# An LSTM cell's update as one scan along the free axis, with VectorE's wide work behind it

### What is the reference?

```python
def step(carry, xw_t):                      # third layer, 512 steps
    prev_h, prev_c = carry
    A = xw_t + prev_h @ Wh
    i, f, o = sigmoid(A[:, 0:H]), sigmoid(A[:, H:2*H]), sigmoid(A[:, 2*H:3*H])
    g = tanh(A[:, 3*H:4*H])
    next_c = f * prev_c + i * g
    next_h = o * tanh(next_c)

def step(h, z_t):                           # fourth layer, 512 steps
    gate = sigmoid(h @ Wh.T + z_t @ Wz.T + b)
    h_new = tanh(h * leak + gate * z_t)
```

### Which lines change?

The cell is made by one recurrence, state = turn * state + add, over 64 elements of a partition, four for each of 16 places: (0, 1), (tanh i, 1), (tanh g, kept), (0.5, 0), where kept = (1 + tanh f) * c. Every fourth state is the new c. f's tanh is an instruction of its own and made first; kept and o's sum stand ahead of the scan on VectorE, and `late` behind it. On TensorE o's products move ahead of the low part of the fourth layer's products.

```diff
@@ ScalarE
-                    act.wait_ge(ig_summed, s + 1)
                     act.wait_ge(f_summed, s + 1)
-                    act.activation(now[:, 0:3 * HB], gate_sums[:, s % 2, 0:3 * HB], ACT.Tanh, scale=0.5 / SCALE)\
-                       .then_inc(igf_act, 1)
+                    act.activation(f_tanh[:, :], gate_sums[:, s % 2, 2 * HB:3 * HB], ACT.Tanh, scale=0.5 / SCALE)\
+                       .then_inc(f_act, 1)
+                    act.wait_ge(ig_summed, s + 1)
+                    act.activation(turn_links[:, 1:3],
+                                   gate_sums[:, s % 2, 0:2 * HB].rearrange("p (n e) -> p n e", n=2), ACT.Tanh,
+                                   scale=0.5 / SCALE).then_inc(ig_act, 1)
...
-                    act.activation(tanh_c[:, :], then[:, 3 * HB:4 * HB], ACT.Tanh, scale=0.5).then_inc(tanh_done, 1)
+                    act.activation(tanh_c[:, :], cell_links[:, 3], ACT.Tanh).then_inc(tanh_done, 1)
@@ VectorE
                     summed(slice(0, 2 * HB), ig_ps[half], slice(0, 4), s).then_inc(ig_summed, 1)
-                late(s)
                 if 0 <= s < T:
-                    dve.wait_ge(igf_act, s + 1)
-                    dve.scalar_tensor_tensor(out=parts[:, :, :], in0=pairs[:, :, 0:HB], scalar=1.0,
-                                             in1=pairs[:, :, HB:2 * HB], op0=ALU.add, op1=ALU.mult)\
-                       .then_inc(parts_done, 1)
+                    dve.wait_ge(f_act, s + 1)
+                    wait(dve, cell_done, s)
+                    dve.scalar_tensor_tensor(out=add_links[:, 2], in0=f_tanh[:, :], scalar=1.0,
+                                             in1=cell_links[:, 3], op0=ALU.add, op1=ALU.mult).then_inc(kept_done, 1)
                     dve.wait_ge(o_done, s + 1)
                     summed(slice(3 * HB, 4 * HB), fo_ps[half], slice(2, 4), s).then_inc(o_summed, 1)
-                    dve.wait_ge(parts_done, s + 1)
-                    dve.scalar_tensor_tensor(out=then[:, 3 * HB:4 * HB], in0=parts[:, 1], scalar=0.5,
-                                             in1=parts[:, 0], op0=ALU.mult, op1=ALU.add).then_inc(cell_done, 1)
+                    dve.wait_ge(ig_act, s + 1)
+                    dve.wait_ge(kept_done, s + 1)
+                    dve.tensor_tensor_scan(out=cell[:, :], data0=cell_turn[:, :], data1=cell_add[:, :], initial=0.0,
+                                           op0=ALU.mult, op1=ALU.add).then_inc(cell_done, 1)
+                late(s)
                 route_step(s)
@@ TensorE, behind the high part of the fourth layer's products
-                    pe.wait_ge(s_lo_ready, scan + 1)
-                    ...
-                    ins.then_inc(s_done, 1)
                 if 0 <= s < T:
                     pe.wait_ge(f_summed, s + 1)
                     ...
                     ins.then_inc(o_done, 1)
+                if 0 <= scan < T:
+                    pe.wait_ge(s_lo_ready, scan + 1)
+                    ...
+                    ins.then_inc(s_done, 1)
                 fill(s)
```

More of the change, by code:

```diff
@@ L195, in build @@
         gate_sums = sb("gate_sums", [P, 2, 4 * HB])
-        cell_gates = sb("cell_gates", [P, 2, 5 * HB])
-        parts = sb("parts", [P, 2, HB])
+        cell_turn = sb("cell_turn", [P, 4 * HB])
+        cell_add = sb("cell_add", [P, 4 * HB])
+        cell = sb("cell", [P, 4 * HB])
+        turn_links = cell_turn[:, :].rearrange("p (e n) -> p n e", n=4)
+        add_links = cell_add[:, :].rearrange("p (e n) -> p n e", n=4)
+        cell_links = cell[:, :].rearrange("p (e n) -> p n e", n=4)
+        f_tanh = sb("f_tanh", [P, HB])
+        o_tanh = sb("o_tanh", [P, HB])
         tanh_c = sb("tanh_c", [P, HB])
@@ L245, in build @@
         f_summed, ig_summed, o_summed = sem("f_summed"), sem("ig_summed"), sem("o_summed")
-        igf_act, o_act = sem("igf_act"), sem("o_act")
-        parts_done, cell_done, tanh_done = sem("parts_done"), sem("cell_done"), sem("tanh_done")
+        f_act, ig_act, o_act = sem("f_act"), sem("ig_act"), sem("o_act")
+        kept_done, cell_done, tanh_done = sem("kept_done"), sem("cell_done"), sem("tanh_done")
         hi_ready, h2_ready, lo_ready = sem("hi_ready"), sem("h2_ready"), sem("lo_ready")
@@ L341, in _ @@
             pool.memset(bias_parts[:, :], 0.0).then_inc(consts, 1)
-            pool.memset(cell_gates[:, 0, 3 * HB:4 * HB], 0.0).then_inc(consts, 1)
+            pool.memset(cell_turn[:, :], 0.0).then_inc(consts, 1)
+            pool.wait_ge(consts, 6)
+            pool.memset(turn_links[:, 3], 0.5).then_inc(consts, 1)
+            pool.memset(cell_add[:, :], 0.0).then_inc(consts, 1)
+            pool.wait_ge(consts, 8)
+            pool.memset(add_links[:, 0:2], 1.0).then_inc(consts, 1)
+            pool.memset(cell[:, :], 0.0).then_inc(consts, 1)
             pool.wait_ge(chain, CH_STATE)
@@ L438, in _ @@
             act.wait_ge(consts, CONSTS)
-            act.activation(table_in[:, :], cell_gates[:, 0, 3 * HB:3 * HB + 1], ACT.Gelu)
+            act.activation(table_in[:, :], cell[:, 0:1], ACT.Gelu)
             for n in range(2):
@@ L467, in _ @@
                 if 0 <= s < T:
-                    now, then = cell_gates[:, s % 2], cell_gates[:, (s + 1) % 2]
+                    act.wait_ge(f_summed, s + 1)
+                    act.activation(f_tanh[:, :], gate_sums[:, s % 2, 2 * HB:3 * HB], ACT.Tanh, scale=0.5 / SCALE)\
+                       .then_inc(f_act, 1)
                     act.wait_ge(ig_summed, s + 1)
-                    act.wait_ge(f_summed, s + 1)
-                    act.activation(now[:, 0:3 * HB], gate_sums[:, s % 2, 0:3 * HB], ACT.Tanh, scale=0.5 / SCALE)\
-                       .then_inc(igf_act, 1)
+                    act.activation(turn_links[:, 1:3],
+                                   gate_sums[:, s % 2, 0:2 * HB].rearrange("p (n e) -> p n e", n=2), ACT.Tanh,
+                                   scale=0.5 / SCALE).then_inc(ig_act, 1)
                 if 0 <= scan < T:
@@ L479, in _ @@
                     act.wait_ge(o_summed, s + 1)
-                    act.activation(now[:, 4 * HB:5 * HB], gate_sums[:, s % 2, 3 * HB:4 * HB], ACT.Tanh,
+                    act.activation(o_tanh[:, :], gate_sums[:, s % 2, 3 * HB:4 * HB], ACT.Tanh,
                                    scale=0.5 / SCALE).then_inc(o_act, 1)
                     act.wait_ge(cell_done, s + 1)
-                    act.activation(tanh_c[:, :], then[:, 3 * HB:4 * HB], ACT.Tanh, scale=0.5).then_inc(tanh_done, 1)
+                    act.activation(tanh_c[:, :], cell_links[:, 3], ACT.Tanh).then_inc(tanh_done, 1)
                 if 0 <= scan < T:
@@ L696, in _ @@
                     summed(slice(0, 2 * HB), ig_ps[half], slice(0, 4), s).then_inc(ig_summed, 1)
-                late(s)
                 if 0 <= s < T:
-                    pairs = now[:, 0:4 * HB].rearrange("p (a x) -> p a x", a=2)
-                    dve.wait_ge(igf_act, s + 1)
-                    dve.scalar_tensor_tensor(out=parts[:, :, :], in0=pairs[:, :, 0:HB], scalar=1.0,
-                                             in1=pairs[:, :, HB:2 * HB], op0=ALU.add, op1=ALU.mult)\
-                       .then_inc(parts_done, 1)
+                    dve.wait_ge(f_act, s + 1)
+                    wait(dve, cell_done, s)
+                    dve.scalar_tensor_tensor(out=add_links[:, 2], in0=f_tanh[:, :], scalar=1.0,
+                                             in1=cell_links[:, 3], op0=ALU.add, op1=ALU.mult).then_inc(kept_done, 1)
                     dve.wait_ge(o_done, s + 1)
                     summed(slice(3 * HB, 4 * HB), fo_ps[half], slice(2, 4), s).then_inc(o_summed, 1)
-                    dve.wait_ge(parts_done, s + 1)
-                    dve.scalar_tensor_tensor(out=then[:, 3 * HB:4 * HB], in0=parts[:, 1], scalar=0.5,
-                                             in1=parts[:, 0], op0=ALU.mult, op1=ALU.add).then_inc(cell_done, 1)
+                    dve.wait_ge(ig_act, s + 1)
[3 more added lines that the diff above has]
+                late(s)
                 route_step(s)
@@ L719, in _ @@
                 if 0 <= s < T:
-                    o = now[:, 4 * HB:5 * HB].rearrange("p (k b) -> p k b", b=B)
+                    o = o_tanh[:, :].rearrange("p (k b) -> p k b", b=B)
                     tc = tanh_c[:, :].rearrange("p (k b) -> p k b", b=B)
@@ L916, in _ @@
                     ins.then_inc(o_done, 1)
+                if 0 <= scan < T:
+                    pe.wait_ge(s_lo_ready, scan + 1)
+                    for o in range(KD):
+                        for k in range(KD):
+                            ins = add(scan_ps[:, o, s_at:s_at + B], leak_p[0][:, k, P * o:P * (o + 1)],
+                                      s_lo[:, scan % 2, k, :])
+                    ins.then_inc(s_done, 1)
                 fill(s)
-CONSTS = 6
+CONSTS = 10
 CH_STATE = 3
```

### What does the profiler show before the change?

The page is one execution under the profiler, slowest core; times in us unless marked ns, Lnnn a source line. Parts: engine busy times, 40 slices in busy tenths (PEclk is TensorE's granted clock), DMA queues, the critical chain, the costliest instruction groups (busy, mean ns, idle before and its releaser), DMA issues.

```text
span 1377.9 us, 82383 instructions
## 1 busy us (share of the span) xinstructions
PE 1273.8 (92%) x33812; PEld 1170.7 (85%) x33812; DVE 1121.3 (81%) x6480; ACT 705.7 (51%) x3748; POOL 580.1 (42%) x1589
## 2 busy tenths in 40 slices
PE   4799999999999999999999999999999999999974
PEld 3688888989888888888888888888888888988873
DVE  5788888888878888888888888888888888888763
ACT  3545555555555555555555555555555555555543
POOL 3424444444444444444444444444444444444322
PEclk9999999999999999999999999999999999999955
DMA  8000000000000000000000000000000000000000
GB/s 278 6 7 12 11 6 12 11 10 11 12 7 11 11 10 11 12 11 6 12 12 10 12 12 10 8 12 10 12 12 12 6 12 11 6 8 8 8 6 8
DMA packets 34635, 22.67 MB, mean 16 GB/s; under 512 B 19281, under 2 KB 33233, under 8 KB 34257
## 3 DMA queue, kind: packets, MB, share of 16 engines
q1 hardware_dynamic: 33024, 17.31, 4.3%
q10 hardware_dynamic: 1232, 0.10, 0.1%
HBM read 13.20 MB, written 4.19 MB: 13 GB/s over the span
## 4 chain that ended last, share of the span: by engine, by line
PE 43%; DVE 41%; issue 9%; ACT 4%; SPq 1%; DMA 1%; POOL 0%; DVEq 0%; POOLq 0%
PE fo_ps L757 12%; PE ig_ps L757 11%; DVE gate_sums L684 10%; PE tok_ps L757 8%; PE scan_ps L757 7%; PE up_ps L757 6%; DVE moe_sum L601 6%; DVE parts L701 5%; DVE h_both L726 4%; ACT cell_gates L471 3%; DVE gated L712 3%; DVE s_pre L717 2%; DVE x1T L667 2%; DVE hid L616 1%; DVE cell_gates L707 1%
## 5 line engine op out<-in xcount | busy, mean ns | idle before, releaser
L418 POOL TENSOR_TENSOR s_lo<-s_hist,s_hi 128x16 f16<-128x16 f32 x511 | 114.9, 225 | 643.4 <-ACT s_hist L488 643.4
L757 PE MATMUL fo_ps<-h_both,Wh_lo 128*128 128x8 f16 x4096 | 255.0, 168 | 60.5 <-DVE h_both L726 49.6
L757 PEld LDWEIGHTS fo_ps<-h_both,Wh_lo 128*128 128x128 f16 x4096 | 176.0, 96 | 134.1 <-DVE h_both L726 115.9
L471 ACT ACTIVATE cell_gates<-gate_sums 128x48 f32<-128x48 f32 x512 | 124.4, 243 | 290.2 <-DVE gate_sums L684 286.8
L400 POOL TENSOR_TENSOR hid_lo<-hid,hid_hi 128x256 f16<-128x256 f32 x320 | 217.0, 682 | 91.8 <-DVE hid L616 36.1
L757 PE MATMUL fo_ps<-h_both,Wh_hi 128*128 128x16 f16 x4096 | 250.6, 169 | 0.3
L684 DVE TENSOR_REDUCE gate_sums<-fo_ps 128x16 f32<-128x32 f32 x1024 | 189.2, 185 | 74.0 <-PE fo_ps L757 68.2
L480 ACT ACTIVATE cell_gates<-gate_sums 128x16 f32<-128x16 f32 x512 | 110.5, 216 | 175.6 <-DVE gate_sums L684 175.6
L757 PE MATMUL up_ps<-x_hi,W1e_hi 128*128 128x128 f16 x1024 | 192.7, 221 | 3.3 <-DVE hid L616 3.3
L757 PE MATMUL up_ps<-x_lo,W1e_hi 128*128 128x128 f16 x1024 | 192.7, 221 | 0.0
L757 PE MATMUL up_ps<-x_hi,W1e_lo 128*128 128x128 f16 x1024 | 192.6, 221 | 0.0
(11 more groups left out here) (163 smaller groups left out, 4689.7 us busy)
## 6 DMA issues: line engine op xcount, KB each, us to landing
x_in<-x_dram SPq DMA_DIRECT2D x32, 128.0 KB, 2.5
out_dram<-y SPq DMA_DIRECT2D x64, 64.0 KB, 1.9
W1e_sb<-W1e_dram SPq DMA_DIRECT2D x4, 512.0 KB, 9.7
W2e_sb<-W2e_dram SPq DMA_DIRECT2D x4, 512.0 KB, 9.5
w_sb<-w_dram SPq DMA_DIRECT2D x3, 512.0 KB, 8.9
Wx_sb<-Wx_dram SPq DMA_DIRECT2D x1, 1024.0 KB, 8.8
Wh_sb<-Wh_dram SPq DMA_DIRECT2D x1, 1024.0 KB, 10.7
gateW<-L_W_dram SPq DMA_DIRECT2D x2, 256.0 KB, 3.4
```

Source lines behind the costliest of these rows:

```text
L418: pool.tensor_tensor(s_lo[:, (scan + 1) % 2], was, s_hi[:, (scan + 1) % 2], ALU.subtract)\
L471: act.activation(now[:, 0:3 * HB], gate_sums[:, s % 2, 0:3 * HB], ACT.Tanh, scale=0.5 / SCALE)\
L757: return mm(to, w, a, start=start, stop=True, skip_group_check=True)
```

### How long did it take before?

| | |
|---|---|
| time, median of 3 runs (us) | 1381.62 (1376.62 to 1382.43) |
| profiled execution, time and span (us) | 1379.71, 1377.9 |
| TensorE busy (us, share of the span) | 1273.8, 92% |
| VectorE busy | 1121.3, 81% |
| ScalarE busy | 705.7, 51% |
| GpSimd busy | 580.1, 42% |
| chain that ended last, by engine | PE 43%, DVE 41%, issue 9%, ACT 4% |

### What happened to the run time?

The edit cost 7.9% of the run time.

| | time (us) | ratio to before | 95% interval |
|---|---|---|---|
| before | 1379.8 (1376.62 to 1382.43) | | |
| after | 1488.08 (1486.33 to 1493.49) | 1.0792 | 1.0754 to 1.0831 |

The change costs 108 us, 0.21 us in each of the 512 steps. First the page of the changed kernel: busy time by engine, and the two groups of the new cell (busy us, mean ns, then idle time before them).

What follows compares the result with a forecast made beforehand. TensorE and the chain from h_both back to h_both nearly tie, so a shorter chain wins at most about 115.9 us. Terms of -29 and +29 us cancel; a little for an extra ScalarE instruction gives 1383 us, range 1350 to 1418.

Steps and rivals of the forecast that it cites:

- the wide work behind the cell delays only VectorE's own next operations: Wide work behind the scan: delays gated 0.30 us and h_both 0.15 us; +29 us in all.
- The gain of 0.17 us in steps without wide work: Eight steps of sixteen: scan replaces parts, o's sum and cell; 0.17 us less, two thirds chain-bound, -29 us.
- the hiding: On VectorE: f's share and o's sum move into the time in which ScalarE makes tanh of i and g.
- The loss of 0.15 us in steps with wide work: Other eight steps: gated 0.30 us later, about 0.15 us spare, h_both slips 0.15 us; a quarter lost, +29 us.
- The scan's price: On VectorE: 64 elements at half rate hold it 0.15 + 0.08 = 0.23 us, an estimate.
- o ahead of the low products: On TensorE: putting o ahead of the scan's low products wins no more than it costs.
- The chances: Whole kernel: faster 0.36, same 0.20, slower 0.44.

### Why was the prediction wrong?

The time was forecast at 1383 us (1350 to 1418), as a gain of 29 us and a loss of 29 us that cancel. It became 1488.08 us. The main cause has two parts. The larger is that VectorE's wide work, moved behind the cell, makes TensorE stand at products of the experts that wait for it: that move alone, in the kernel before, took 1469.96 us, 89 us more. The other is the scan's length: with the wide work put back ahead of the scan the kernel took 1436.03 us, and with an operation of 16 elements (without the factor 1 + tanh i) in the place of the scan's 64 as well, 1389.93 us. Taken off the whole change in this order, the wide work's place is 52 us of the 108, the scan's length 46 us, and all the rest about 10 us.

**The step that failed most: the wide work behind the cell delays only VectorE's own next operations.** The prediction counted it as 0.15 us that h_both comes later (by way of gated and s_pre, the fourth layer's two operations ahead of it), 29 us in all, and never asked who else waits for the wide work. TensorE's filling does: the operation that makes hid reads up_ps, which products of the experts write next, and moe_sum reads tok_ps, which other products write next. TensorE's products run in the order of the program, so the next step's gate products stand behind them: in one such step they start 0.23 us after h_both ends, where 0.06 us is the median. In the kernel before, two of these operations in sixteen steps ended 0.56 and 0.62 us after the sum of i and g, and TensorE took the products behind them with no idle time; with the change they end 1.24 and 1.32 us after it, and TensorE stands 0.59 and 0.52 us each time. In all, the waits of these weight loads rose from 7.5 us to 79.8 us. With only the four awaited operations of sixteen steps put back ahead of the scan, the kernel took 1436.77 us, as with all eight; with only the other four put back, 1488.01 us, as with none. So what the prediction priced, the delay of h_both by wide work that nobody on TensorE awaits, made no difference in these runs, which all have the scan.

**How 72 us of new waits become 52 us.** Put back ahead, the wide work leaves TensorE 143.8 us of waits for h_both and 1.4 us for its low part, against 95.2 and 13.2 us behind the scan: a step that starts late waits less. That leaves 72 - 49 + 12 = 35 us. The rest fits the clock. The mean granted clock falls from 0.953 to 0.941; a stretch at 1.2 GHz counts one half, so the time at 1.2 GHz is 2 x 0.059 x 1491.7 = 176 us against 2 x 0.047 x 1433.8 = 135 us, and 41 us more at half rate cost at most 21 us. The fit is rough: for the move alone the same sum gives 74 us of waits and 34 us of clock, where 89 us were lost. In the trace, TensorE stands 0.52 us for moe_sum ahead of a stretch at 1.2 GHz in which 24 products take 2.59 us, at 0.108 us each against 0.056 us at full clock. With the awaited half of the wide work behind the scan, 24 of 27 such short stretches begin in the step of this moe_sum or the next one, with it ahead 1 of 13. That it is the standing that brings the clock down was not tried by itself.

**The gain of 0.17 us in steps without wide work.** It was the old 0.40 us from parts (the old cell's first operation) to the cell's end less 0.23 us for the scan, with kept, which is (1 + tanh f) * c, and o's sum hidden behind ScalarE. The scan was sized well: 0.29 us long, the next instruction 0.21 us after its start. The difference was not: 0.40 us ran to the end of the old cell and 0.23 us only to the next instruction, and like against like it is 0.40 less 0.29, or 0.32 less 0.21, 0.11 us. Nor was the hiding. The scan starts 0.10 us after kept ends, so kept stands in the chain: in a step that nothing disturbs the scan starts 0.57 us after the sum of i and g, where parts started at 0.53 to 0.54, and the gain to the next instruction is 0.07 us (0.78 against 0.85). And kept starts 0.26 us earlier than parts did, while more of GpSimd's hid_lo is still to come: 0.48 us instead of 0.19 in one such step, ending 0.05 us after hid_lo ends, and 304 ns on average where parts took 226. Averaged over the eight places of a chunk without wide work (the median at each place, steps 64 to 447), the time from the sum to h_both went from 1.445 us to 1.46: no gain at all.

The Trainium skill, "SBUF — State Buffer", section "SBUF: two separate sides", has it that VectorE with two operands in SBUF and GpSimd take one port pair by an exclusive lock, so that the later one waits for the whole instruction. The trace agrees: kept, with two such operands, ends 0.05 us after hid_lo.

**The loss of 0.15 us in steps with wide work.** In the same averages it is 0.21 us (1.534 to 1.746). Either half of the change makes most of it alone. With the wide work moved in the kernel before, it is 0.19 us (1.724), near the forecast. With the wide work put back ahead of the scan, it is still 0.15 us (1.685), because behind wide work nothing of kept, o's sum and scan is hidden, and in one such step these three hold VectorE for 0.49 us where the old three took 0.32. With the short operation in the scan's place it is 0.05 us (1.583). So the slip was there about as forecast; it was not what cost most. Over steps 64 to 447 the mean from the sum to h_both is 1.490 us before, 1.608 with the change, 1.595 with the wide work ahead and 1.499 with the short operation as well. Between the last two, 512 times 0.096 us is 49 us, and the times differ by 46 us; between the change and the wide work ahead, 512 times 0.013 us is 7 us, and the times differ by 52 us.

**The scan's price.** The Trainium skill, "DVE: opcode table, instruction layouts, handler registers and perf-mode slots", section "6. Datapath and trigger behaviour", states that this scan runs at half throughput. The trace agrees: 64 elements hold VectorE 0.21 us, where a reduction of 64 elements holds it 0.14 us; the 0.07 us between them are near 64 times 1.25 ns, the time of one element that the prediction had worked out from two rows of the kernel before. The price was right. What it replaces was not: kept and o's sum still stand in front of the scan, so it takes the place of one short operation, which holds VectorE 0.10 us, and that costs the 46 us.

**o ahead of the low products,** taken for neutral, cost 6 us when it was made alone (1386.09 us).

**The chances** gave 0.44 to slower; the range failed because the way to the high side that mattered, TensorE standing behind VectorE's wide work, was not among the ways considered. The waits of the kernel before, 7.5 us in all for hid and moe_sum, did not give it away: two of the four came just in time, and only their distance to the products behind them shows it.

### What carries over to other kernels?

An operation that "costs nothing" where it stands may still be awaited: before moving it back, look up who reads its result and who needs the buffer that it frees, above all on an engine that works in the order of the program and has the critical work queued behind the products that wait. One long instruction in the place of two short ones is a gain only if what feeds it is hidden in every kind of step; here it was not hidden behind wide work, nor where another engine's operation stood over it. Wait times of two engines share slack: the move alone cost 89 us and with the scan 52 us, so parts of a change are not to be added.

### What did the runs show of the hardware that was not expected?

The gap between the end of one VectorE operation and the start of a dependent one was 0.03 us (median of 512) for the old cell behind parts, but 0.10 us for the new cell behind kept, with the scan and with a plain operation alike. The visible difference is that the new cell has two waits in front of it, for ScalarE and for kept; that this makes the gap was not tried.

TensorE's mean granted clock differed between kernels that all keep it 89 to 93% busy, and in none of which it stands idle for 1 us at a stretch from 150 to 1250 us. It was 0.972 in the run with the short cell, 0.969 before, 0.953 with the wide work ahead, 0.948 with the wide work moved alone, and 0.941 with the whole change. It does not follow the sum of the waits: summed over h_both, hid and moe_sum, TensorE waited 14 us less than before with o's products ahead alone, and the clock was 0.959; with the wide work moved alone it waited 10 us more than with the whole change. Executions of one kernel differ too, 0.958 to 0.969 before.
